# A scan whose constant operand moves from SBUF to PSUM, in a two-part graph network

### Which function is being tuned?

```python
h = jnp.maximum(_layernorm(x, axis=-1), 0.0)
# _L0_gnn_ref, with x = h
for i in range(3):
    msg = jax.nn.relu(x[src] + edge_attr)                       # 206250 x 128
    aggr = jax.ops.segment_sum(msg, dst, num_segments=N_NODES)  # 6250 x 128
    h = x + aggr
    h = h @ W1[i] + b1[i]
    h = jax.nn.relu(_bn(h, g_mlp[i], be_mlp[i]))
    h = h @ W2[i] + b2[i]
    h = _bn(h, g_out[i], be_out[i])
    if i != 2:
        h = jax.nn.relu(h)
    x = h
# then _L1_gnn_ref: attention over the same edges with softmax per destination
```

### What does the change do?

The constant one is copied once per layer from `onec` in SBUF to one column of PSUM bank 3, beside the constants that lie there, and the scan takes its first operand from that column. The scan's second operand and its output stay in SBUF. Nothing else changes.

```diff
@@ -265,6 +265,7 @@
         winp = nps[:, 3, 0:WIN]
         blkp = nps[:, 3, P:P + NT]
         iotap = nps[:, 3, 2 * P:2 * P + SW]
+        onep = nps[:, 3, 2 * P + SW:2 * P + SW + 1]
 
@@ -802,7 +803,7 @@
                         if part == 3:
                             link.step(nc.vector.tensor_tensor_scan(
-                                cum.rearrange("p s c -> p (s c)"), onec[:, 0:1].to_broadcast([P, NT * SGC]),
+                                cum.rearrange("p s c -> p (s c)"), onep.to_broadcast([P, NT * SGC]),
                                 inblk.rearrange("p s c -> p (s c)"), 0.0, ALU.mult, ALU.add))
@@ -919,6 +920,7 @@
                     nc.vector.tensor_copy(iotap, iotaw[:, :])
                     nc.vector.tensor_copy(winp, iotaw[:, 0:WIN])
                     nc.vector.tensor_scalar(blkp, iotaw[:, 0:NT], 1.0, None, ALU.add)
+                    nc.vector.tensor_copy(onep, onec[:, :])
```

### Where does the old version spend its time?

One profiled execution on the slowest core, in us unless ns is written; L12 is line 12 of the kernel. 1 busy time (PEld: TensorE's weight loads), 2 busy tenths in 40 slices (PEclk: granted clock), 3 DMA queues, 4 the chain that ended last, 5 costly groups with the idle time before them and its releaser, 6 DMA issues. The chain is left out here.

```text
span 6984.3 us, 125037 instructions
## 1 busy us (share of the span) xinstructions
PE 5249.7 (75%) x43071; PEld 4733.0 (68%) x43072; DVE 4077.3 (58%) x8551; ACT 1922.8 (28%) x3180; POOL 4412.3 (63%) x4309
## 2 busy tenths in 40 slices
PE   1555655565565699999799998878888888888886
PEld 1555555555455598989689897667777777777773
DVE  5555655555565577777777777334444444444444
ACT  1444444444444533333433333000000000000000
POOL 3677777777777255555255553077777777777740
PEclk8777777777777799999999999556777767676765
DMA  7666666666666377777577775133333333333311
GB/s 169 213 230 235 216 232 233 223 230 227 233 219 212 139 262 265 261 268 256 182 266 258 272 257 190 48 82 81 80 81 80 80 80 80 78 82 80 80 45 34
DMA packets 672349, 1194.06 MB, mean 171 GB/s; under 512 B 215765, under 2 KB 469459, under 8 KB 658855
## 3 DMA queue, kind: packets, MB, share of 16 engines
q1 hardware_dynamic: 444626, 836.53, 34.5%
q0 software_dynamic: 137216, 285.72, 14.2%
q10 hardware_dynamic: 90324, 69.76, 3.2%
HBM read 920.20 MB, written 271.41 MB: 171 GB/s over the span
## 5 line engine op out<-in xcount | busy, mean ns | idle before, releaser
L759 POOL DMA_INDIRECT work<-table,idx x1584 | 1526.5, 964 | 1133.2 <-DVE idx L880 473.8
L1559 POOL DMA_INDIRECT work<-table,idx x1616 | 1683.7, 1042 | 720.3 <-issue 513.8
L1093 PE MATMUL wps<-work 128*128 128x136 f32 x10404 | 1624.7, 302 | 206.6 <-ACT work L951 192.7
L848 DVE TENSOR_TENSOR work<-nps,ring 128x544 f32<-128x544 f32 (+1 forms) x1326 | 941.6, 710 | 1126.5 <-PE wps L1093 1068.2
L1093 PEld LDWEIGHTS wps<-work 128*128 128x128 f32 x10404 | 1394.4, 202 | 278.4 <-ACT work L951 228.5
L749 POOL DMA_INDIRECT slots_d<-xden x1088 | 1184.4, 1089 | 368.8 <-issue 323.8
L951 ACT ACTIVATE work<-work 128x512 f32<-128x512 f32 (+1 forms) x1326 | 822.0, 620 | 1627.3 <-DVE work L852 1550.1
L852 DVE TENSOR_TENSOR work<-nps,ring 128x512 f32<-128x512 f32 (+1 forms) x1326 | 895.8, 676 | 53.0 <-PE nps L1082 50.4
L1643 DVE TENSOR_TENSOR ring<-nps,work 128x1024 f32<-128x1024 f32 x202 | 247.3, 1224 | 987.3 <-DMA work<-table,idx 987.0
L1581 PE MATMUL nps<-we,work 128*128 128x256 f32 x1616 | 683.3, 518 | 136.6 <-ACT work L1780 136.6
L1082 PE MATMUL nps<-zall,xden 128*128 128x128 bf16 (+1 forms) x10404 | 727.3, 219 | 11.5 <-DVE zall L893 11.5
(11 more groups left out here) (265 smaller groups left out, 5794.3 us busy)
## 6 DMA issues: line engine op xcount, KB each, us to landing
ring<-slots_d SPq DMA_DIRECT2D x102, 3315.0 KB, 12.8
work<-in_edge_attr SPq DMA_DIRECT2D x195, 512.0 KB
xden<-in_edge_attr SPq DMA_DIRECT2D x136, 512.0 KB
slots_d<-xden SPq DMA_DIRECT2D x68, 994.5 KB
onehot_d<-work ACTq DMA_DIRECT2D x408, 128.0 KB
work<-in_edge_attr SPq DMA_DIRECT2D x201, 256.0 KB, 2.8
work<-table,idx POOLq DMA_INDIRECT x3200
slots_d<-xden SPq DMA_DIRECT2D x68, 663.0 KB
```

What stands on the lines that cost most here:

```text
L759: nc.gpsimd.indirect_dma_start(gx[:, s, j * D:(j + 1) * D], None, table, bass.IndirectOffsetOnAxis(ap=idx[:, s, j:j + 1], axis=0),).then_i ...
L848: nc.vector.tensor_tensor(edst[:, i, 0:n, :], iotap.unsqueeze(1).to_broadcast([P, n, SW]), slotted[:, par, q * QT:q * QT + n, D:D + 1].to_ ...
L1093: last = nc.tensor.matmul(wps[par][:, 0:SW], emsg[:, i, t * D:(t + 1) * D], edst[:, i, t, :], start=(q == 0 and t == 0), stop=(q == QUADS ...
L1559: nc.gpsimd.indirect_dma_start(gx[:, s, j * DH:(j + 1) * DH], None, table2, bass.IndirectOffsetOnAxis(ap=idx[:, s, j:j + 1], axis=0)).then ...
```

### How long did it take before?

| | before |
|---|---|
| time, median of 3 | 6982.89 us |
| profiled execution, its own time | 6986.11 us |
| its span | 6984.3 us |
| PE busy | 5249.7 us (75%) |
| DVE busy | 4077.3 us (58%) |
| POOL busy | 4412.3 us (63%) |
| ACT busy | 1922.8 us (28%) |
| POOL, L749 scatters | x1088, 1184.4 us, mean 1089 ns |

### Did it help?

Run time stayed within half a per cent, down by 0.41%.

The kernel after takes 6951.19 us (median of 5 runs, 6944.05 to 6969.1) against 6980.98 us (6979.56 to 6983.9) beside it: a ratio of 0.9959, 95% interval 0.9944 to 0.9973. That is 30 us faster, where 73 us were forecast. The profiled execution is the slowest of the five (6969.1 us, span 6967.3 us), so its gain over the one before is only 17 us; the other four took 6944 to 6951 us.

The account below looks back on a forecast made before the run. The prediction took GpSimd, never resting in the first layer, to set the supergroup's period. Removing 32 scan stalls of 2.28 us, 73 us, gave 6982.9 - 73 = 6910 us, range 6897 to 6928.

Parts of the forecast that it names:

- The stall: First layer's scan: reading two SBUF operands, VectorE shuts GpSimd out; one in PSUM lets the scatter pass, scan staying about 3.41 us.
- The size of the stall: Scatter issued under the scan: stalls of 2.07 and 2.48 us, on average 2.28 us, in 32 scans, 73 us.
- All on GpSimd's path: Loop over supergroups, first layer: GpSimd never rests and sets the 65.3 us period, so all 73 us come off the time.
- small losses are likely where another wait comes close: Caveat to the 73 us gain, given no size; one added copy per layer was put at well under 1 us.

### Why was the prediction half right: the stall went, its time did not?

**The stall. Right.** The prediction said that VectorE shuts GpSimd out of SBUF while the scan reads two SBUF operands, and that one operand in PSUM would end this. Before, a scatter issued under the 3.41 us scan took 3.04 us in one supergroup and 3.45 us in the next, against 0.97 us alone; with the constant in PSUM three scatters pass under the same scan at 0.97 us each. The scan itself kept its 3.41 us. Over 29 supergroups (of 4096 edges, with 32 scatters each) the scatters' time above 0.97 us in the half that holds the scan fell from 2.52 to 0.16 us. The Trainium skill, page "SBUF — State Buffer", section "Who interferes with whom", says that a VectorE instruction with two SBUF inputs contends with a GpSimd instruction that reads SBUF, and one with at most one SBUF input (outside the two-port modes) does not. By this rule the scan before should block and the scan after should not; the scatters of 3.04 us and of 0.97 us agree. That the scatter's instruction reads SBUF is taken from its operands, which lie there.

**The size of the stall. Nearly right.** Forecast were 2.28 us in each of 32 supergroups, 73 us; the scan's half fell by 2.36 us. The prediction had not foreseen that another stall, under the product of `ranks` and `inblk`, both in SBUF, would shrink too, from 1.39 to 0.63 us in the other half. Why is open; the times at which scatters start against it are not the same any more, but no run held them fixed.

**"All on GpSimd's path". Wrong, and this is the step that failed.** The prediction took GpSimd, which waited for nobody from 800 to 2200 us, for the only thing that sets the period from one supergroup to the next, and the sum gave the period all of the 73 us. There is a second loop. A supergroup's last scatter is followed by the read-back of the sorted rows; VectorE and ScalarE then work on them in 13 pieces, the quads; behind quad 8 ScalarE copies the slot numbers for the fourth and last batch of the next supergroup's scatters; and that batch ends with the next last scatter. Before, this copy ended 51.2 us after the last scatter on average and GpSimd came for it at 55.0 us, so it never showed as a wait. In the kernel after GpSimd is there at 51.8 us, but the copy ends at 53.5 us, and the scatter that needs it starts 0.8 us behind its end. GpSimd now waits 2.48 us in each supergroup. The stalls fell by 3.12 us, and 0.64 us of that is left in the period. The prediction did say that small losses are likely where another wait comes close, but it did not size them, and it held the other engines' times fixed while GpSimd's changed.

**Why the copy became later.** With the 0.8 us of hand-over the copy had 3.0 us to spare, more than the 2.28 us forecast. An estimate from these means: had it stayed at 51.2 us, GpSimd would have waited about 0.2 us and not 2.48 us. But in ScalarE's order the copy stands behind the one-hot step of quad 8, and this step now waits for an earlier one-hot store to land: 2.2 us in each supergroup against 0.1 us before (63.2 against 4.0 us in all), while quad 8 itself comes at the same time as before (48.3 and 48.4 us). The store is issued when it was, but the large fill of blank rows now goes out 1.7 us ahead of it, where it went out 0.7 us behind it: SyncE issues the fill behind an edge load that waits for GpSimd's scatters, and these are done sooner. With this fill issued some 10 us later, behind the next edge load, the store waits fell to 0.3 us, so the fill was what made the store late. Yet that kernel took 6950.9 us, because SyncE now issued the read-back 1.6 us later and quad 8 came 1.7 us later.

**The main cause of the small gain** is that this copy stands behind the one-hot step in ScalarE's order and so comes after GpSimd is ready for it. With the copy in the same quad but ahead of the one-hot step the kernel took 6901.1 us instead of 6951.2 us. With it moved one quad earlier it took 6897.0 us, and GpSimd's wait for it fell from 87.8 to 9.8 us; moved one quad later it took 7109.4 us (one run). The move to the earlier quad without the PSUM constant gave 6975.5 against 6983.4 us. So 30 us and 8 us alone became 86 us together. With the copy out of the way the PSUM constant is worth 78 us, near the 73 us of the forecast.

### What carries over to other kernels?

When an engine never waits, its period is still only a lower bound of the loop. Before you credit a gain, look at how early each of its inputs is ready, hand-over included, and do not count on more than the smallest margin. Then ask whether the margin itself will hold: here it was 3.0 us, enough for the 2.28 us forecast, and the copy came 2.3 us later. An instruction that shuts another engine out is worth removing, but the engine set free also lets transfers out sooner, so ask which transfers they will now meet. And a small copy that releases the busiest engine should not stand behind work in the same in-order queue that it does not need; here moving it was worth 54 us after the change and 8 us before it.

### What did the runs show that was not expected?

- A stall under a VectorE instruction isn't a constant of it: the product of two SBUF operands kept its 1.8 us, while the scatters' excess in its half of the supergroup went from 1.39 to 0.63 us when the scan in front of it had changed.
- Moving a 994 KB fill by about 10 us took a 2.2 us wait away from one step and let a read-back go out 1.6 us later, with no change in the time (6950.9 against 6951.2 us).
- Two changes that are worth 30 us and 8 us alone are worth 86 us together, because the move takes away the wait that the PSUM constant lays bare, and without the constant there is no such wait.
